# Kronecker experts on crosswise quadrants of TensorE, and normed attention with the values folded into the output matrix

## The diff under test

In the two-row products of the experts (`up` both stages, first stage of `down`), groups of eight pairs are taken two at a time; in the second group of each two, the rows' outputs go to the other half of the partitions, so four matmuls in a row use four different quadrants of the array. `gather_up` no longer uses tables filled up with zeros to 128 rows; it contracts over 64 experts, with 32 output columns, so that eight tiles of 64x32 are used in turn, with twice as many matmuls. All tables but one stay in SBUF; only `a_up` and `b_down` share a room and are loaded in every chunk, with 0.5 MB each instead of up to 2 MB. The one-hot matrices are twice as wide, and ScalarE copies them in several pieces. In the attention the norms and their reciprocals are formed once per head (8 rows per 128 channels, put side by side as 128 columns) and spread back by a matmul; the values' matrix is multiplied with the output weights ahead of the loop (`merge`), which replaces the step against the values.

```diff
--- before.py
+++ after.py
@@ gram_attention
...
+                for g in range(P // ROWS):
+                    mm = pe.matmul(pn[g * ROWS:(g + 1) * ROWS, 0:P], per_head[:, :], prod[:, n % DEPTH, g * P:(g + 1) * P],
+                                   start=True, stop=True)
+                mm.then_inc(n_ready, 1)
+
+            def spread(n):
+                pe.wait_ge(inv_ready, n + 1)
                 if n >= DEPTH:
                     pe.wait_ge(scaled_ready, n - DEPTH + 1)
-                elif n == 0:
+                else:
+                    pe.wait_ge(heads_landed, 16 * (P // ROWS))
                     pe.wait_ge(gm_ready, B)
+                    pe.wait_ge(vb_ready, 1)
+                for g in range(P // ROWS):
+                    mm = pe.matmul(pm[:, n % DEPTH, g * P:(g + 1) * P], to_head[:, g, :], inv[:, n % DEPTH, :],
+                                   start=True, stop=True)
+                mm.then_inc(spread_ready, 1)
+
+            def merge(b):
+                pe.wait_ge(gm_ready, b + 1)
+                if b == 0:
+                    pe.wait_ge(weights_ready, 2)
+                    pe.wait_ge(turned_out_0, NT // 2)
+                elif b == 1:
+                    pe.wait_ge(fold_kept, B)
                 else:
-                    pe.wait_ge(vb_ready, 1)
-                pe.matmul(pm[:, n % DEPTH, :], gm[:, b, k, 1, :], qt[:, n % QTS, :], start=True, stop=True).then_inc(m_ready, 1)
+                    pe.wait_ge(merge_kept, b - 1)
+                for k in range(DT):
+                    mm = pe.matmul((pa, pn)[b % 2][:, k * D:(k + 1) * D], gm[:, b, 1, k, :], wos[:, k, :], start=True, stop=True)
+                mm.then_inc(merge_ready, 1)
...
-                        mm = pe.matmul(py[:, j % DEPTH, t, :], scaled[:, (c * DT + k) % KEPT, col:col + P], wos[:, k, :],
+                        mm = pe.matmul(py[:, j % DEPTH, t, :], scaled[:, (c * DT + k) % KEPT, col:col + P], merged[:, c * CH // S, k, :],
...
             keys(3)
+            merge(0)
+            merge(1)
             biases()
...
-            def scale(n):
+            def inverse(n):
                 dve.wait_ge(norm_ready, n + 1)
                 if n >= DEPTH:
-                    dve.wait_ge(scaled_ready, n - DEPTH + 1)
-                dve.reciprocal(inv[:, n % DEPTH, :], norm[:, n % DEPTH, :]).then_inc(inv_ready, 1)
-                dve.wait_ge(inv_ready, n + 1)
-                dve.wait_ge(m_ready, n + 1)
+                    dve.wait_ge(spread_ready, n - DEPTH + 1)
+                dve.tensor_scalar(inv[:, n % DEPTH, :], norm[:, n % DEPTH, :], FLOOR, None, ALU.max).then_inc(floored, 1)
+                dve.wait_ge(floored, n + 1)
+                dve.reciprocal(inv[:, n % DEPTH, :], inv[:, n % DEPTH, :]).then_inc(inv_ready, 1)
+
+            def scale(n):
+                dve.wait_ge(spread_ready, n + 1)
                 if n >= KEPT:
                     dve.wait_ge(y_ready, (n // DT - KEPT // DT + 1) * 2)
-                dve.scalar_tensor_tensor(scaled[:, n % KEPT, :], inv[:, n % DEPTH, :], CEIL, pm[:, n % DEPTH, :],
-                                         ALU.min, ALU.mult).then_inc(scaled_ready, 1)
+                dve.tensor_tensor(scaled[:, n % KEPT, :], pm[:, n % DEPTH, :], qt[:, n % QTS, :], ALU.mult).then_inc(scaled_ready, 1)
...
@@ kronecker_weights
-    slots = [m.sb(f"expert_slot{i}", [P, T.W2, T.W2]) for i in range(2)]
+    up_tables = [m.sb(f"up_table{i}", [P, T.W1, T.W1]) for i in range(2)]
+    down_tables = [m.sb("down_table0", [P, T.JOBS, T.W2]),
+                   up_tables[1][:, :, :].rearrange("p n j -> p (n j)").rearrange("p (n j) -> p n j", j=T.W2)]
+    rd = m.sb("rd", [P, T.W2, T.E])
     xb = m.sb("xb", [P, T.PAIRS, T.K2 * T.W1])
-    ru = m.sb("ru", [P, 4 * DT, E])
+    ohu = m.sb("ohu", [P, 2, 2, T.K2, P])
+    ru = ohu[:, 0, :, :, :].rearrange("p r k n -> p (r k n)").rearrange("p (j e) -> p j e", e=E)
...
@@ kronecker_experts
             for c in range(CHUNKS):
-                sp.wait_ge(gathered, gather_number(c, 0, JOBS))
-                sp.dma_start(slots[0][:, 0:JOBS, :], a["a_down"]).then_inc(slot_landed[0], 16)
                 sp.wait_ge(gathered, gather_number(c, 1, JOBS))
-                sp.dma_start(slots[1][:, :, :], a["route_down"]).then_inc(slot_landed[1], 16)
-                sp.wait_ge(logits_ready, c + 1)
-                sp.dma_start(slots[1][:, 0:JOBS, :], a["b_down"]).then_inc(slot_landed[1], 16)
+                sp.dma_start(down_tables[1], a["b_down"]).then_inc(b_down_landed, 16)
                 if c + 1 < CHUNKS:
                     tokens_in(c + 1, 0)
-                    sp.wait_ge(gathered, gather_number(c, 2, JOBS))
-                    sp.dma_start(slots[0][:, :, :], a["b_up"]).then_inc(slot_landed[0], 16)
                     sp.wait_ge(gathered, gather_number(c, 3, JOBS))
-                    sp.dma_start(slots[1][:, :, :], a["a_up"]).then_inc(slot_landed[1], 16)
+                    sp.dma_start(up_tables[1][:, :, :], a["a_up"]).then_inc(a_up_landed, 16)
...
-                for i in range(JOBS):
+                if c and phase == 0:
+                    pe.wait_ge(y_kept, c * GROUPS // 4)
+                if c and phase == 1:
+                    pe.wait_ge(a_up_landed, 16 * c)
+                pe.wait_ge(ohu_ready, 2 * c + 1 + phase)
+                for i in range(0, JOBS, 2):
                     g = gather_number(c, phase, i)
                     ring_free(g, phase)
+                    ring_free(g + 1, phase)
+                    if g == RING - 2:
+                        pe.wait_ge(ohu_ready, 2)
                     for f in range(PER_BANK):
                         for r2 in range(2):
-                            mm = pe.matmul(ring[r2 * W2:(r2 + 1) * W2, g % RING, f * P:(f + 1) * P],
-                                           slots[phase][:, i * PER_BANK + f, :], ohu[:, r2, phase, :],
-                                           start=True, stop=True)
-                    mm.then_inc(gathered, 1)
+                            for k in range(K2):
+                                for u in range(2):
+                                    half, to = slice(u * E, (u + 1) * E), (r2 * K2 + k) * W1
+                                    mm = pe.matmul(ring[to:to + W1, (g + u) % RING, f * P:(f + 1) * P],
+                                                   up_tables[phase][half, i // 2 * PER_BANK + f, :],
+                                                   ohu[half, phase, r2, k, :], start=True, stop=True)
+                                    if f == PER_BANK - 1 and r2 and k:
+                                        mm.then_inc(gathered, 1)
 
...
-                for g in range(GROUPS):
-                    if g >= BUFS:
-                        pe.wait_ge((mid_act, mid_dve)[(g - BUFS) % 2], (c * GROUPS + g - BUFS) // 2 + 1)
+                for d in range(DOUBLES):
+                    if d >= 3:
+                        pe.wait_ge(mid_act, c * DOUBLES + d - 2)
+                        pe.wait_ge(mid_dve, c * DOUBLES + d - 2)
                     for i in range(G):
-                        pair = g * G + i
-                        for r2 in range(2):
-                            half = slice(r2 * W2, (r2 + 1) * W2)
-                            mm = pe.matmul(ring[half, g % BUFS, i * W2:(i + 1) * W2], xb[half, pair, :],
-                                           g1[half, pair, :], start=True, stop=True)
-                    mm.then_inc(s1_ready, 1)
...
+                        for o in range(2):
+                            g = 2 * d + o
+                            pair = g * G + i
+                            for r2 in range(2):
+                                half, to = slice(r2 * W2, (r2 + 1) * W2), (r2 + o) % 2 * W2
+                                mm = pe.matmul(ring[to:to + W2, first_bank(g), i * W2:(i + 1) * W2], xb[half, pair, :],
+                                               g1[half, pair, :], start=True, stop=True)
+                            if i == G - 1:
+                                mm.then_inc(s1_ready, 1)
-                for g in range(GROUPS + LAG):
-                    if g < GROUPS:
-                        n = c * GROUPS + g
-                        if n >= BUFS:
-                            pe.wait_ge(t_act, n - BUFS + 1)
-                            pe.wait_ge(t_dve, n - BUFS + 1)
+                for d in range(DOUBLES + 1):
+                    if d < DOUBLES:
+                        n = c * GROUPS + 2 * d
+                        if n >= ROOMS:
+                            pe.wait_ge(t_act, n - 2)
+                            pe.wait_ge(t_dve, n - 2)
                         for i in range(G):
-                            pair = (i % T.CLASSES) * W1 + g * 2 + i // T.CLASSES
-                            for r2 in range(2):
-                                half = slice(r2 * W2, (r2 + 1) * W2)
-                                mm = pe.matmul(ring[half, g % BUFS, i * W2:(i + 1) * W2], h[half, pair, :],
```

(212 more changed lines are left out.)

91 lines of the change are left out of this document (37 added, 54 removed).

## The computation

```python
# normed attention
dots = jnp.einsum('bhid,bhjd->bhij', q, k)
norm = jnp.sqrt(jnp.sum(dots * dots, axis=-1, keepdims=True))
attn = dots / jnp.maximum(norm, EPS) * norm_g + norm_b
out = jnp.einsum('bhij,bhjd->bhid', attn, v)
...
# Kronecker experts, once 32x32 -> 64x64 (up, then gelu), once 64x64 -> 32x32 (down)
logits = x_flat @ W_router.T
vals, idx = jax.lax.top_k(logits, top_k)          # top_k 2 of E 64
probs = jax.nn.softmax(vals, axis=-1)
Y = jnp.einsum('nkoi,nij,nkpj->nkop', A[idx], xs, B[idx])
out = jnp.einsum('nkop,nk->nop', Y, probs).reshape(-1, d_out1 * d_out2)
```

## The kernel as it stood

| what | before |
|---|---|
| median of three runs | 2554.72 us |
| the profiled execution's own time | 2549.33 us |
| its span in the profile | 2547.5 us |
| TensorE matmul busy | 2346.8 us (92%) |
| TensorE weight load busy | 1416.0 us (56%) |
| VectorE busy | 1812.2 us (71%) |
| ScalarE busy | 1360.0 us (53%) |
| GpSimd busy | 333.9 us (13%) |
| mean granted TensorE clock | 0.97 |

### One profiled run, no edit

One profiled execution on the slowest core, in us unless ns is written; L12 is line 12 of the kernel. 1 busy time (PEld: TensorE's weight loads), 2 busy tenths in 40 slices (PEclk: granted clock), 3 DMA queues, 4 the chain that ended last, 5 costly groups with the idle time before them and its releaser, 6 DMA issues. The chain is left out here.

```text
span 2547.5 us, 50628 instructions
## 1 busy us (share of the span) xinstructions
PE 2346.8 (92%) x21302; PEld 1416.0 (56%) x21302; DVE 1812.2 (71%) x2930; ACT 1360.0 (53%) x2242; POOL 333.9 (13%) x191
## 2 busy tenths in 40 slices
PE   7999999999999897899999999879979789888886
PEld 4522222222222374477777777756544678878785
DVE  2888888888886175698899998944979355544545
ACT  4477777777777564555545555542323253424343
POOL 4300000000000014000000000002024533332420
PEclk9999999999999999999999999989989899999998
DMA  6462242322400111000000000010012422222220
GB/s 183 133 85 29 26 51 26 41 36 27 51 1 1 33 50 34 1 1 1 1 1 1 1 1 1 1 39 1 0 72 88 136 92 56 99 66 81 94 86 19
DMA packets 84953, 111.03 MB, mean 44 GB/s; under 512 B 19059, under 2 KB 67830, under 8 KB 82166
## 3 DMA queue, kind: packets, MB, share of 16 engines
q1 hardware_dynamic: 84726, 107.79, 18.0%
HBM read 82.19 MB, written 25.17 MB: 42 GB/s over the span
## 5 line engine op out<-in xcount | busy, mean ns | idle before, releaser
L420 DVE TENSOR_REDUCE top<-scores 128x1 f32<-128x1024 f32 x512 | 602.7, 1218 | 108.5 <-PE scores L256 108.5
L403 ACT ACTIVATE XT<-front 128x512 f32<-128x512 f32 x1024 | 552.7, 599 | 153.1 <-PE front L267 140.5
L267 PE MATMUL front<-qs,ks 99*128 99x512 bf16 x1024 | 347.8, 384 | 8.9 <-ACT XT L403 4.6
L256 PE MATMUL scores<-ks,qs 96*128 96x512 bf16 x1024 | 342.8, 382 | 5.0 <-DVE top L420 4.9
L267 PEld LDWEIGHTS front<-qs,ks 99*128 99x128 bf16 x1024 | 97.7, 97 | 325.0 <-ACT XT L403 237.8
L1090 DVE SCALAR_TENSOR_TENSOR both<-both,picks,expd 128x1024 f32<-128x1024 f32 x128 | 162.1, 1278 | 0.0
L1010 ACT ACTIVATE act_t<-pw_e 128x1024 f32<-128x1024 f32 x32 | 32.8, 1026 | 234.6 <-PE pw_e L920 234.6
L256 PEld LDWEIGHTS scores<-ks,qs 96*128 96x128 bf16 x1024 | 100.4, 98 | 101.0 <-DVE top L420 12.7
L1083 DVE TENSOR_TENSOR both<-sim 128x1024 f32<-128x1024 f32 x128 | 150.6, 1219 | 0.0
L981 ACT ACTIVATE expd<-both,shift 128x1024 f32<-128x1024 f32 x128 | 138.1, 1140 | 4.3 <-DVE both L1083 3.8
L898 PE MATMUL pg<-XT,spare 128*128 128x512 f32 x256 | 123.7, 606 | 8.5 <-DVE early L1029 8.5
(11 more groups left out here) (319 smaller groups left out, 3985.5 us busy)
## 6 DMA issues: line engine op xcount, KB each, us to landing
qs<-q_parts SPq DMA_DIRECT2D x96, 128.0 KB, 6.3
ks<-k_parts SPq DMA_DIRECT2D x96, 128.0 KB, 6.9
expert_slot<-in_b_up SPq DMA_DIRECT2D x4, 2048.0 KB, 8.2
expert_slot<-in_a_up SPq DMA_DIRECT2D x4, 2048.0 KB, 10.1
expert_slot<-in_route_down SPq DMA_DIRECT2D x4, 2048.0 KB, 11.0
hot_d<-kept_xt SPq DMA_DIRECT2D x112, 64.0 KB, 2.0
q_parts<-spare SPq DMA_DIRECT2D x16, 384.0 KB, 3.0
k_parts<-spare SPq DMA_DIRECT2D x16, 384.0 KB, 3.0
```

The lines of the kernel that those rows point to most:

```text
L256: mm = pe.matmul(scores[:, slot, half * CH:(half + 1) * CH], qs[0:STACK, u % SLOTS, h, q * P:(q + 1) * P], ks[0:STACK, u % SLOTS, h, half ...
L267: pe.matmul(scores_t[:, n % BANKS, :], ks[0:ROWS, u % SLOTS, h, kb * P:(kb + 1) * P], qs[0:ROWS, u % SLOTS, h, qh * CH:(qh + 1) * CH], sta ...
L403: act.activation(probs[:, t % DEPTH, h, :], scores_t[:, n % BANKS, :], ACT.Exp, scale=float(HD) ** -0.5).then_inc(probs_ready, 1)
L420: dve.tensor_reduce(top[:, n % TOPS:n % TOPS + 1], scores[:, slot, :], AX.X, ALU.max).then_inc(job_read, 1)
```

## Measured

Faster: a run takes 0.6% less time than it did.

| | before | after |
|---|---|---|
| median | 2551.82 us (7 runs) | 2537.26 us (7 runs) |
| ratio | | 0.994, 95% interval 0.992 to 0.996 |
| span in the profile | 2547.5 us | 2539.5 us |
| matmul instructions | 21302 | 23606 |
| TensorE matmul busy | 2346.8 us | 2229.5 us |

The kernel is 0.6% faster, about 15 us where 115 were forecast. TensorE is busy 117 us less, and nearly all of that has come back as idle time. The next rows are from the chain of waits of the kernel after, in its last chunk (start us, us, what): a piece of the up gather (L2171, once L2107), the first up stage (L2191, once L2123), the second up stage (L2206, once L2135) with ScalarE's gelu (L2361, once L2281), the routing (L2219, once L2148), the down gather (L2258, once L2183) and the first down stage with its partner (L2282 and L2298, once L2205 and L2220). They answer to the earlier trace rows.

What follows compares the result with a forecast made beforehand. TensorE's issue of small float32 matmuls was taken to bound the experts. Savings of 35 us (first up stage), 35 and 8 (first down stage), 27 and 6 (gathers), 12 (attention), together about 123, less some 10, gave 2440 us, 2400 to 2485.

Steps and rivals of the forecast that it cites:

- Crosswise products go at 17 ns in place of 34: Experts' 64-column products: four quadrants halve time per instruction; first up stage saves 35 us, first down stage 35 plus 8.
- An up gather of 512 instructions takes 8.7 us in place of 14.2: Experts' up gathers: about 17 ns per instruction; five phases save 27 us, three behind VectorE's normalisation 6 us.
- The second up stage gains nothing, as gelu ends it.: Experts' second up stage: no saving, because ScalarE's gelu of 15.08 us ends it.
- The attention saves 12 us.: Attention loop: reciprocal shrinks to a quarter, TensorE then bounds; 16 us saved, less about 4 us for merging.
- 10 us off for gaps in the issue.: Whole kernel: some 10 us taken off the saving for likelier issue gaps and longer one-hot copies.
- The other side: tiles of 64x32 don't overlap beyond two at a time.: Gather phases double to 28 us (110 us more), crosswise products gain 39, attention 12; ends near 2610 us; slower 0.04.

## Afterwards

### Why the prediction was wrong: TensorE's instruction supply

Forecast were 2440 us, from 2400 to 2485; measured were 2537.26, a ratio of 0.994 (0.992 to 0.996). The main cause is shown: in the changed stages of the experts TensorE runs as fast as its instructions arrive. They come in blocks of 256, about 127 matmuls with their weight loads, and a block comes in 3.7 to 4.0 us; that is 30 ns per matmul instruction, whatever tiles they use. Before, the products already went at 29 to 34 ns, so there was almost nothing to gain; the gathers went at 56 ns with half the instructions, so doubling these used up what faster tiles gave. With the same columns in half as many gather instructions the kernel took 2492.69 us; with half as many instructions in the products, 2471.17. (These kernels, and the one below on two quadrants, keep the columns but don't compute the model's results; they show where the time goes, not a kernel to use.) That the change is faster at all comes from the attention alone.

- *Crosswise products go at 17 ns in place of 34, saving 35 us in the first up stage and 43 in the down stages.* This step failed. The pace inside a block was right (16.5 ns), but a gap of 1.6 to 1.9 us followed each block. The first up stage and the down stages saved 7 us each. The price of before was off too: of the 12.08 us behind the 34 ns, 3.4 us ran at a granted clock of 0.50 (1.2 GHz); at full clock 290 instructions took 8.28 us, 29 ns each, so two quadrants were already about as fast as the supply. With the products put back on two quadrants, at an unchanged number of instructions, the time was 2539.35 us, the same as with the change.
- *An up gather of 512 instructions takes 8.7 us in place of 14.2, 33 us in all.* This failed by the same cause, and turned to a loss: 512 instructions at the supply's pace take 15 us, and the gathers of all chunks went from 127.1 to 135.6 us.
- *The second up stage gains nothing, as gelu ends it.* It lost 6 us: gaps in its own instructions (1.6 to 1.9 us after each block of 127) hold back gelu, which had bound it before.
- *The attention saves 12 us.* Right: the experts start 14.5 us earlier with the whole change, 12.6 earlier with the attention's part alone, which took 2535.94 us (0.9935 of before). The way was right as well: the reciprocal fell from 3342 to 953 ns, and in the loop TensorE was busy for 88.78 of 90 us (84.97 before).
- *10 us off for gaps in the issue.* The term was named and mis-sized: TensorE's waits for "issue" in the experts, in which it waits for nothing that the profile shows, rose from 27 to 128 us.
- *The other side: tiles of 64x32 don't overlap beyond two at a time.* They do: with 256 columns each, a gather phase took 8.4 us for 256 instructions, 33 ns each; before, 128 columns on tiles of 128x64 took 56 ns.

The paces that I took for possible came from stages where 17 ns is held only for 32 to 91 instructions and slower ones follow. Before the change no stage of the experts ran at that pace for longer than a block. And the profile of before had the limit in it. The chain of the kernel before in the down stages, where two kinds of matmul average (1.08 + 0.58)/64 = 26 ns:

```profile
2249.38 0.43 issue
2249.80 0.43 PE ring_s L2220 x16
2250.24 1.08 PE ring_s L2205 x32
2251.31 0.58 PE ring_s L2220 x32
2251.90 1.08 PE ring_s L2205 x32
2252.98 0.35 PE ring_s L2220 x14
2253.33 0.70 issue
```

Between two gaps stand 16 + 32 + 32 + 32 + 14 = 126 matmuls and 3.95 us: the same block and the same time as after the change. From that, 512 instructions take about 16 us, an estimate (3.95 x 512/126), and the sum for the experts would have come out near zero.

Open is why a block takes 3.75 us; no run changed it. The eight instruction packets that came in 30 us took 2.1% of the time of 16 DMA engines, which makes some 1.3 us each (an estimate: 0.021 x 16 x 30 / 8), so the transfer itself fills about a third of it. The wider gathers and wider products weren't tried together.

### What to carry to other kernels

Beside the columns, count the instructions: here a stage of small float32 matmuls took the longer of what the array needs and about 30 ns per matmul instruction with its weight load. Regular "issue" gaps with the same number of instructions between them, in any stage of the profile, held that limit already before the change. Where it bound, fewer and wider instructions helped and more tiles at once didn't; with products twice as wide, the tiles paid again (36.8 us on four quadrants against 60.0 on two in the first up stage). Whether the model's results can be had with such wide instructions isn't shown here.

### What the runs showed of the hardware that was not expected

- TensorE's instructions came in 16 KB packets at one per 3.75 us in stages that used them faster, with no data moving beside them; during the down gather (61 ns per instruction), from 2472 to 2487 us, one packet came in 15 us. The slow stage built up no large store: behind it only 128 + 64 + 23 matmul instructions ran before the next long gap.
- Whether the gaps cost clock as well stays open. In the last chunk the second up stage kept TensorE busy for 15.00 of 15.00 us before and 8.49 of 15.80 after; in the routing that follows, the granted clock was 1.00 before (all of it at 2.4 GHz) and 0.74 after (partly at 1.2 GHz), and the same 256 instructions took 7.2 and 9.65 us. But in the first chunk of before the routing also ran at 0.81 and took 8.8 us, behind a second up stage without gaps (15.10 of 15.10 us busy); and in the kernel with the products back on two quadrants, whose second up stage had no gaps either, it ran at 0.70 in the last chunk. Over four chunks the routing stage took 55.0 us before and 58.9 after. Rows of the view by stretches (us, busy time of TensorE, its weight loads, VectorE, ScalarE and GpSimd, granted clock, DMA share, GB/s), of before the second up stage and the routing of the last chunk and the routing of the first, then of after those of the last chunk:

```profile
2450.90:2465.90 15.00, 15.00 (x514) 14.87 (x509) 11.96 (x16) 13.16 (x15) 8.93 (x3) 1.00 0.02 5
2467.90:2475.10 7.20, 7.17 (x256) 6.93 (x256) 0.00 (x0) 1.40 (x2) 4.30 (x2) 1.00 0.02 5
...
2062.80:2071.60 8.80, 8.80 (x257) 8.63 (x257) 0.00 (x0) 0.00 (x0) 4.18 (x2) 0.81 0.02 4
```

```profile
2438.50:2454.30 15.80, 8.49 (x513) 7.87 (x503) 10.29 (x16) 13.41 (x15) 8.79 (x3) 1.00 0.02 5
2457.00:2466.70 9.70, 9.60 (x256) 9.36 (x256) 0.00 (x0) 1.51 (x3) 3.72 (x1) 0.74 0.01 3
```
